# One block for the whole six-stage decoder program, x loaded by group, position bias made inside the first stage

**Profile.** The page is one execution under the profiler, slowest core; times in us unless marked ns, Lnnn a source line. Parts: engine busy times, 40 slices in busy tenths (PEclk is TensorE's granted clock), DMA queues, the critical chain, the costliest instruction groups (busy, mean ns, idle before and its releaser), DMA issues. The chain is left out here.

```text
span 1713.5 us, 39634 instructions
## 1 busy us (share of the span) xinstructions
PE 1534.7 (90%) x15207; PEld 1155.6 (67%) x15207; DVE 963.2 (56%) x2612; ACT 839.0 (49%) x1567; POOL 588.8 (34%) x583
## 2 busy tenths in 40 slices
PE   2989999995999969999976999985999999998998
PEld 2767777763666647777753666664888888886775
DVE  1234444434667745555534898875566667666314
ACT  1545555443666634333323777762655655553431
POOL 1344444423112100111104776752333434434024
PEclk8999999997999979999996999998999999998999
DMA  4700000000000039700000000000000000000233
GB/s 136 203 25 7 7 7 7 7 1 8 8 7 9 6 122 383 280 0 0 0 18 8 2 2 2 2 2 13 5 6 2 10 10 12 7 8 20 79 89 85
DMA packets 73330, 68.86 MB, mean 40 GB/s; under 512 B 19406, under 2 KB 52811, under 8 KB 73035
## 3 DMA queue, kind: packets, MB, share of 16 engines
q1 hardware_dynamic: 71114, 62.36, 11.4%
q0 software_dynamic: 2048, 4.20, 0.8%
HBM read 24.58 MB, written 41.96 MB: 39 GB/s over the span
## 5 line engine op out<-in xcount | busy, mean ns | idle before, releaser
L1136 ACT COPY s_pT<-bank 77x512 f32<-77x512 f32 (+1 forms) x256 | 139.7, 584 | 94.7 <-PE bank L1313 94.4
L1313 PE MATMUL bank<-ident,s_p 128*77 128x128 f32 (+1 forms) x1024 | 146.9, 283 | 22.8 <-ACT s_pT L1136 13.0
L1914 POOL TENSOR_TENSOR s_p<-s_p,s_inverse 128x616 f32<-128x616 f32 x64 | 78.3, 1229 | 228.2 <-DVE s_inverse L2037 228.2
L1483 ACT ACTIVATE s_hT<-bank,w_s_b 128x512 f32<-128x512 f32 x128 | 87.9, 687 | 139.3 <-PE bank L1596 137.8
L1313 PEld LDWEIGHTS bank<-ident,s_p 128*77 128x77 f32 (+1 forms) x1024 | 114.3, 146 | 59.0 <-issue 36.2
L1049 POOL TENSOR_TENSOR s_p<-s_p,s_peak 128x1024 f32<-128x1024 f32 x64 | 120.0, 1896 | 55.3 <-DVE s_peak L1196 55.3
L1604 PEld LDWEIGHTS bank<-w_s_w2T,s_hT 128*128 128x128 f32 x1024 | 122.5, 192 | 23.9 <-issue 16.3
L1604 PE MATMUL bank<-w_s_w2T,s_hT 128*128 128x128 f32 x1024 | 124.2, 276 | 0.0
L1596 PE MATMUL bank<-s_ln_xnT,w_s_w1T 128*128 128x512 f32 x256 | 122.2, 605 | 0.0
L1129 ACT ACTIVATE s_p<-s_p 128x616 f32<-128x616 f32 (+1 forms) x128 | 109.1, 883 | 19.1 <-POOL s_p L1049 15.5
L1562 DVE SCALAR_TENSOR_TENSOR s_total<-bank,s_combine,s_total 128x128 f32<-128x128 f32 x256 | 72.1, 344 | 71.8 <-PE bank L1604 70.4
(11 more groups left out here) (300 smaller groups left out, 3482.0 us busy)
## 6 DMA issues: line engine op xcount, KB each, us to landing
sorted_tokens<-s_zero SPq DMA_DIRECT2D x8, 4096.0 KB, 29.5
s_rows<-sorted_tokens SPq DMA_DIRECT2D x48, 64.0 KB, 1.8
routed_tokens<-s_routed SPq DMA_DIRECT2D x12, 256.0 KB, 2.3
w_s_gateup<-s_gateup SPq DMA_DIRECT2D x1, 2048.0 KB
out<-x_all SPq DMA_DIRECT2D x8, 256.0 KB, 2.7
s_ctxT<-ctxT SPq DMA_DIRECT2D x8, 154.0 KB, 2.1
s_ctx<-ctxT SPq DMA_DIRECT2D x8, 154.0 KB, 2.5
lam_scratch<-s_soft SPq DMA_DIRECT2D x8, 128.0 KB, 1.7
```

Source lines behind the costliest of these rows:

```text
L1136: nc.scalar.copy(pT[0:keys, b % 2, 4 * q:4 * q + 4, :].rearrange("m h t -> m (h t)"), bank[0:keys, flip_bank("p", b, q), :]).then_inc(drai ...
L1313: last = nc.tensor.transpose(bank[0:keys, into, j * T:(j + 1) * T], p[:, b % 2, 4 * q + j, :], core.ident[:, :])
L1483: nc.scalar.activation(hT[:, e % 2, c, :], bank[:, HIDDEN + k % 4, :], ACT.Gelu, bias=w.s3_b1[:, k:k + 1]).then_inc(hT_ready, 1)
L1914: nc.gpsimd.tensor_tensor(part, part, inverse[:, b % 2, heads].unsqueeze(2).to_broadcast([P, HU, M]), ALU.mult).then_inc(share_ready, 1)
```

**Old kernel.**

| what | value |
|---|---|
| time, median of 3 runs | 1717.79 us |
| profiled execution, own time | 1715.3 us |
| its span | 1713.5 us |
| PE busy | 1534.7 us, 90% of the span |
| DVE busy | 963.2 us, 56% |
| ACT busy | 839.0 us, 49% |
| POOL busy | 588.8 us, 34% |
| mean granted TensorE clock | 0.962 of full speed |

**Task.**

```python
def _L0_attn_ref(x, Wq, Wk, Wv, Wg, bg, Wdl, Lparam, Wo, ln_g, ln_b):
    ...
    g = -jax.nn.softplus(x @ Wg.T + bg)
    dl = (x @ Wdl.T).reshape(b, t, H, LV)
    lam = jax.nn.softplus(dl + Lparam[None, None])
    G = jnp.cumsum(g, axis=1)
    scores = jnp.einsum('bthd,bshd->bhts', q, k) * scale
    ...
    decay = jnp.exp(logdecay)                      # logdecay = G[t] - G[s], masked
    lamw = jnp.einsum('bthl,tsl->bhts', lam, lvl_oh)
    A = scores * decay * lamw
    y = jnp.einsum('bhts,bshd->bthd', A, v).reshape(b, t, H * HD)
    out = y @ Wo.T + x
    ...
def _L1_attn_ref(x, Wqkv, Wout, Wpos, coeffs):
    ...
    table = jax.vmap(_fir_fft, in_axes=(0, None))(coeffs, proto).T
    ...
    pos_feat = table[idx]                          # idx from |i - j|, no use of x
    pos_bias = jnp.einsum('ijf,hf->hij', pos_feat, Wpos)
    ...
    logits = jnp.einsum('bihd,bjhd->bhij', q, k) * scale + pos_bias[None]
    ...
x = x + _L0_attn_ref(_layernorm(x), ...)      # stage 1: 8 heads of 128, decay and dyadic levels
x = x + _L0_xattn_ref(_layernorm(x), ctx_1024, ...)   # stage 2: 16 heads of 8 on 77 keys
x = x + _L0_ffn_ref(_layernorm(x), ...)       # stage 3: 8 experts, top 2
x = x + _L1_attn_ref(_layernorm(x), ...)      # stage 4: 16 heads of 8 with pos_bias
x = x + _L1_xattn_ref(_layernorm(x), ctx_1024, ...)   # stage 5: 16 heads of 64 on 77 keys
x = x + _L1_ffn_ref(_layernorm(x), ...)       # stage 6: 16 experts, top 1, and a shared expert
```

**Change tried.** All stages now add their instructions to one block. Between stages each engine waits for itself on the last semaphore of the stage before (`x_to`, returned by every stage) and for its weights. Semaphores start from zero; those used in stages 1 and 2 are cleared by GpSimd in the first turn of stage 3 and used again from stage 4 on. `x` is loaded in 8 pieces of 4 batches: the first piece goes ahead of every weight, then the three small tensors that the first chain needs, and pieces 2 to 7 go after the first level exchange. The first chain runs before the fold instead of behind it, and the fold uses 5 banks in turn. The loads of the later stages' weights are spread over stage 1, behind one level exchange each. The position bias is made by three kinds of extra steps in stage 1 (`filters`, `head_bias`, `flip_bias`), with the copies out of PSUM on ScalarE where VectorE did them before, and with the folded weights' tiles of stage 1 as temporary storage. The diff below is cut, and shifts of indentation are left out of it.

```diff
-        self.local = ctx
-        self.fresh = []
+        self.block = None
+        self.credited = []
+        self.taken, self.cleared = [], []
+        self.set_back = ctx.enter_context(nc.semaphore("semaphores_set_back"))
+        self.passed = ctx.enter_context(nc.semaphore("set_back_passed"))
...
+    def wait_set_back(self, engine):
+
+        engine.wait_ge(self.set_back, 1)
+        engine.sem_inc(self.passed, 1)
+
     def semaphore(self, name):
 
-        s = self.local.enter_context(self.nc.semaphore(name))
-        self.fresh.append((s, CREDIT))
+        s = self.ctx.enter_context(self.nc.semaphore(name))
+        self.credited.append(s)
         return s
 
     def plain_semaphore(self, name):
 
-        s = self.local.enter_context(self.nc.semaphore(name))
-        self.fresh.append((s, 0))
-        return s
+        if self.cleared:
+            return self.cleared.pop()
+        self.taken.append(self.ctx.enter_context(self.nc.semaphore(name)))
+        return self.taken[-1]
...
-    def start_stage(self, weights_landed, count):
-
-        nc, fresh, self.fresh = self.nc, self.fresh, []
-        with nc.Block() as block:
-            @block.gpsimd
-            def _(pool):
-                for s, start in fresh:
-                    pool.sem_clear(s)
-                    if start:
-                        pool.sem_inc(s, start)
-
-            @block.sync
-            def _(sp):
-                sp.wait_ge(weights_landed, count)
...
-    w.s1_wq = w.load("s1", "w_s1_q", [P, H1, D], a["s1_wq"].rearrange(heads, s=P))
-    w.s1_wk = w.load("s1", "w_s1_k", [P, H1, D], a["s1_wk"].rearrange(heads, s=P))
-    w.s1_wv = w.load("s1", "w_s1_v", [P, H1, D], a["s1_wv"].rearrange(heads, s=P))
-    w.s1_woT = w.load("s1", "w_s1_oT", [P, H1, D], a["s1_woT"].rearrange(heads, s=P))
-    w.s1_small = w.load("s1", "w_s1_small", [P, SMALL], a["s1_small"])
-    w.s1_bias = w.load("s1", "w_s1_bias", [P, SMALL], a["s1_bias"].unsqueeze(0).to_broadcast([P, SMALL]))
+    w.s1_wq = w.load("s1_fold", "w_s1_q", [P, H1, D], a["s1_wq"].rearrange(heads, s=P))
+    w.s1_wk = w.load("s1_fold", "w_s1_k", [P, H1, D], a["s1_wk"].rearrange(heads, s=P))
+    w.s1_wv = w.load("s1_fold", "w_s1_v", [P, H1, D], a["s1_wv"].rearrange(heads, s=P))
+    w.s1_woT = w.load("s1_fold", "w_s1_oT", [P, H1, D], a["s1_woT"].rearrange(heads, s=P))
+    w.s1_small = w.load("s1_first", "w_s1_small", [P, SMALL], a["s1_small"])
+    w.s1_bias = w.load("s1_first", "w_s1_bias", [P, SMALL], a["s1_bias"].unsqueeze(0).to_broadcast([P, SMALL]))
...
+        FOLD, FOLDS = 2, 5
+        FILTERED, BY_HEAD, BIAS = 10, 11, 22
+        filtered = w.s1_wq[0:FILTERS, 0:2, :].rearrange("p k d -> p (k d)")[:, 0:SPAN]
+        by_head = w.s1_wk[0:H, 0:2, :].rearrange("p k d -> p (k d)")[:, 0:SPAN]
+        reversed_bias = (w.s1_wv, w.s1_woT)
...
+            if step == FILTERED:
+                take("filtered", 0)
+            if step == BY_HEAD:
+                take("by_head", 0)
+            if 0 <= step - BIAS < 4:
+                take("bias", step - BIAS)
...
+            def load_x(g):
+                if g >= 2:
+                    sp.wait_ge(x_landed[g % 2], g // 2 * 16)
+                sp.dma_start(core.x[:, g * G:(g + 1) * G, :],
+                             a["x"][g * G:(g + 1) * G, :, :].rearrange("n t d -> t n d")).then_inc(x_landed[g % 2], 16)
...
-                    if g == 0:
-                        w.start_loads(sp, lambda stage: stage != "s1")
...
+            def spread_bias():
+                sp.wait_ge(drained, place["by_head", 0] + 1)
+                sp.dma_start(bias_dram[:, :], by_head).then_inc(bias_spilled, 16)
+                sp.wait_ge(bias_spilled, 16)
+                for k in range(2):
+                    runs = bass.AP(bias_dram.tensor, k * H1 * SPAN, [[1, P], [SPAN, H1], [1, T]])
+                    sp.dma_start(reversed_bias[k][:, :, :], runs).then_inc(bias_landed, 16)
+
+            load_x(0)
+            w.start_loads(sp, lambda stage: stage == "s1_first")
+            load_x(1)
+            w.start_loads(sp, lambda stage: stage == "s1_fold")
+            w.start_loads(sp, lambda stage: stage == "s1")
+            load_constants(0)
+            load_constants(1)
+            rearrange_levels(0)
+            for g in range(2, GROUPS):
+                load_x(g)
+            w.start_loads(sp, lambda stage: stage == "bias")
+            rearrange_levels(1)
+            w.start_loads(sp, lambda stage: stage == "s2")
+            rearrange_levels(2)
+            w.start_loads(sp, lambda stage: stage == "s3")
+            rearrange_levels(3)
+            spread_bias()
+            w.start_loads(sp, lambda stage: stage == "s4")
+            rearrange_levels(4)
+            w.start_loads(sp, lambda stage: stage == "s5")
+            rearrange_levels(5)
+            w.start_loads(sp, lambda stage: stage == "s6")
+            rearrange_levels(6)
+            rearrange_levels(7)
...
+            def keep_filtered():
+                act.wait_ge(filled, place["filtered", 0] + 1)
+                act.wait_ge(fold_kept, H1)
+                nc.scalar.copy(filtered, bank[0:FILTERS, ring_bank("filtered", 0), 0:SPAN]).then_inc(drained, 1)
+
+            def keep_by_head():
+                act.wait_ge(filled, place["by_head", 0] + 1)
+                nc.scalar.copy(by_head, bank[0:H, ring_bank("by_head", 0), 0:SPAN]).then_inc(drained, 1)
+
+            def keep_bias(k):
+                act.wait_ge(filled, place["bias", k] + 1)
+                nc.scalar.copy(w.bias[:, 4 * k:4 * k + 4, :].rearrange("p h t -> p (h t)"),
+                               bank[:, ring_bank("bias", k), :]).then_inc(drained, 1)
...
-                    nc.vector.tensor_scalar(qk[:, h, :], bank[:, h, 0:D], float(D) ** -0.5, None, ALU.mult)
-                    nc.vector.tensor_copy(vo[:, h, :], bank[:, h, D:2 * D]).then_inc(fold_kept, 1)
+                into = FOLD + h % FOLDS
+                nc.vector.tensor_scalar(qk[:, h, :], bank[:, into, 0:D], float(D) ** -0.5, None, ALU.mult)
+                nc.vector.tensor_copy(vo[:, h, :], bank[:, into, D:2 * D]).then_inc(fold_kept, 1)
 
                 def moments_of(g):
+                if g == 0:
+                    dve.wait_ge(constants_ready, 2)
+                dve.wait_ge(x_landed[g % 2], (g // 2 + 1) * 16)
...
-                    if step == FIRST:
-                        for h in range(H1):
-                            fold_keep(h)
...
+                if step == SOFT:
+                    for h in range(H1):
+                        fold_keep(h)
...
                 def fold(h):
-                    nc.tensor.matmul(bank[:, h, 0:D], w.s1_wq[:, h, :], w.s1_wk[:, h, :], start=True, stop=True)
-                    nc.tensor.matmul(bank[:, h, D:2 * D], w.s1_wv[:, h, :], w.s1_woT[:, h, :], start=True,
+                into = FOLD + h % FOLDS
+                if h >= FOLDS:
+                    pe.wait_ge(fold_kept, h - FOLDS + 1)
+                nc.tensor.matmul(bank[:, into, 0:D], w.s1_wq[:, h, :], w.s1_wk[:, h, :], start=True, stop=True)
+                nc.tensor.matmul(bank[:, into, D:2 * D], w.s1_wv[:, h, :], w.s1_woT[:, h, :], start=True,
                                      stop=True).then_inc(fold_done, 1)
...
+            def filters():
+                into = fill("filtered", 0)
+                pe.wait_ge(w.landed["bias"], w.count["bias"])
+                nc.tensor.matmul(bank[0:FILTERS, into, 0:SPAN], w.coeffsT[:, :], w.ramp[:, :], start=True,
+                                 stop=True).then_inc(filled, 1)
+
+            def head_bias():
+                into = fill("by_head", 0)
+                pe.wait_ge(drained, place["filtered", 0] + 1)
+                nc.tensor.matmul(bank[0:H, into, 0:SPAN], w.wposT[:, :], filtered, start=True,
+                                 stop=True).then_inc(filled, 1)
+
+            def flip_bias(k):
+                into = fill("bias", k)
+                pe.wait_ge(bias_landed, 32)
+                half, first = k // 2, 4 * (k % 2)
+                nc.tensor.matmul(bank[:, into, :], w.flip[:, :],
+                                 reversed_bias[half][:, first:first + 4, :].rearrange("p h t -> p (h t)"), start=True,
+                                 stop=True).then_inc(filled, 1)
+
                 for step in range(FIRST, LAST):
                     if 0 <= step < BATCH:
                     if group_at(step, SOFT) is not None:
                         sums_of(group_at(step, SOFT))
+                if step == SOFT:
+                    pe.wait_ge(w.landed["s1_fold"], w.count["s1_fold"])
+                    for h in range(H1):
+                        fold(h)
+                    pe.wait_ge(fold_kept, H1)
+                if step == FILTERED:
+                    filters()
+                if step == BY_HEAD:
+                    head_bias()
+                if 0 <= step - BIAS < 4:
+                    flip_bias(step - BIAS)
+
+        def x_to(engine):
```

(221 more changed lines are left out.)

2802 lines of the change are left out of this document (1361 added, 1441 removed).

**After the run.** Change in run time: -3.4%.

The changed kernel takes 1660.28 us (median of 4 runs, 1658.21 to 1661.29) against 1717.63 us (4 runs, 1716.95 to 1718.96). The ratio is 0.966, with a 95% interval of 0.9648 to 0.9673. The direction was forecast, but 57 us went and not 42.5, and the time lies 1.7 us under the range.

A forecast was written before the change was run, and what follows sets the result against it. TensorE is 90% busy, so mainly its standstills at the start and at stage hand-overs can go. Start 12.5, level exchange 5, boundaries 10 and bias 15 sum to 42.5 us: 1717.8 to 1675, range 1662 to 1690.

The forecast's parts named there:

- The start: Start of stage 1: first norm near 5 us, first level product about 37 instead of 49.59; 12 to 13 us off.
- The level exchange: Stage 1: the level product's 5.9 us wait, with the second group's exchange queued behind later weights' loads; about 5 us off.
- The strongest counter-case: Stage 1: level exchanges and folding weights queue behind loads on SyncE, eight waits of 6 us, 1723 us; chance of slower 0.02.
- The boundaries: Hand-overs between stages and inside stage 5: one takes 2.6 us, a plain wait keeps 0.3; 10 us off, some partly hidden.
- five places: The hand-overs into stages 2, 3, 5, inside 5 and into 6, together 10 us off.
- The fifth place: The hand-over inside stage 5, one of five that together give 10 us; no size of its own.
- The bias: GpSimd's 21.63 us idle into stage 4 falls to 1.9, 19.7 off; bias matmuls add 4.5 in stage 1; 15 net.

**Why the prediction was wrong.**

**The outcome and its main causes.** The change took 57 us off a kernel in which TensorE was already busy 90% of the time, from places where TensorE stood still or ran at the half clock. The largest part is the start, where the first level product of stage 1 (the matmul of `s_level` with `w_band`) came at 27.50 us instead of 49.59. It came earlier mostly because the first norm no longer waited for the loads of stage 1 and all of x: with those loads put back in their old order in the changed kernel, the time rose by 16.1 us to 1676.43, with the first norm at 20.38 us instead of 3.79. The bias off the serial path is the second (with it made between stages 3 and 4 again, in one block, the time rose by 11.6 us to 1671.87). The spread weight loads show 8.3 us by the sixth batch's level product. The last part is that semaphores are no longer cleared between stages. In the kernel before, GpSimd clears 209 of them one by one, 0.07 us each, 14.6 us in all, and no computing engine is busy meanwhile. These 14.6 us lie partly in the parts already named: 36 clears stand at the start and 32 around the bias. No run took the clearing away by itself.

**The start: right mechanism, size wrong, 12.5 us forecast and 22.1 measured.** This term alone was off by 9.6 us, and it is the step that failed. The forecast put the first norm near 5 us, and it came at 3.79. It then added the old chain of 16 us (first norm to cumulative sums), the old fold of 6.3 (the matmuls that fold the weights) and the old rest of 10 (up to the level product) one behind the other, 32.3 us. The changed kernel needed 23.7: 12.2 for the chain (3.79 to 15.94), 5.0 for the fold (to 20.93) and 6.6 for the rest (to 27.50). In the kernel before, chain and fold ran at the same time, both from 23.58 us, and the 16 us of the old chain already held 4 us in which VectorE made the fold's copies first, so this part of the fold was counted twice; with the fold moved and nothing else, the chain took 12.0 (23.60 to 35.60). The fold took 1.3 us less because its matmul pairs, 0.43 us apart at first and 0.22 later, changed to the faster step 5.2 us after the fold's start before and 3.1 us after it in the changed kernel. The old rest of 10 us ran in part at the half clock, 1.2 GHz, which was granted from 32.2 to 45.9 us: TensorE had waited 2.42 us behind the fold, and waited 2.75 us again at 36 to 39 us. The query product took 3.58 us there and 1.95 in the changed kernel, and the wait just ahead of that product 1.99 us there and 0.58 in the changed kernel. With nothing but the fold moved behind the chain in the kernel before, norm to level product took 24.3 us instead of 26.0 and the time fell from 1717.75 to 1714.22 (2.6 us by the ratio, 0.8 to 4.1), where the forecast's way of adding would have made it rise by 6.3. So the order of chain and fold was itself a small gain and not a cost.

**The level exchange: right mechanism, size off by 3.3 us, 5 forecast and 8.3 measured.** A wait of 5.9 us went, as forecast. The forecast had nothing for the clock, and the other 2.4 us were the half clock that came with the wait: before, the level product that ended the wait took 3.79 us instead of 2.05, and the product of `s_v` with `s_aT` behind it 2.65 instead of 1.95, with the clock at 0.50 from 93.7 to 100.5 us. The cause is the order on SyncE. Before, it issued later weights from 44.49 to 86 us, and the second group's spill of levels to DRAM stood behind them at 85.99. With all later weights issued together in the changed kernel, behind the pieces of x, TensorE waited 14.07 us at that product and the time was 1675.43, 15.2 us more.

The Trainium skill, in "DMA: Bandwidth & Descriptors", section "Issuing engines are not separate DMA queues", says that DMAs issued by different engines share the same 16 DMA engines, and that issuing from several saves only the sequencer's time, "which is usually small relative to the DMA itself". Here SyncE was taken up with issuing for 41.5 us, for as long as the transfers ran (237 GB/s from 50 to 87 us), so the issuing was not small beside them. A second issuing engine for the levels was not tried, so how much of the wait it would have saved is open.

**The strongest counter-case did not come.** The fear was that the level exchanges queue behind the spread loads in each group, 6 us each, for 1723 us. In the changed kernel no wait for the level operand is over 0.3 us. The mechanism is real, as the 14.07 us show, but one exchange stands ahead of each batch of weights, and a group takes about 42 us, so each load is long issued when the next spill is due.

**The boundaries: size near in part by luck, cause not the one implied.** Forecast were 10 us for five places, a part of them taken as hidden. What the 54 us between the two traces leave for them is 8.4: 53.9 less 22.1, 8.3 and 20.1, with the 5.0 of the bias given back. Read place by place it is more: into stages 2, 3, 5 and 6 the hand-overs took 15.6 us together before (2.59, 3.39, 5.95 and 3.62) and 2.1 after, 13.4 less. Some 5.0 us were lost again inside stages 2 to 6, nearly 4 of them after the start of stage 5; why stays open. The fifth place, inside stage 5, shows 0.2 us. The forecast spoke of blocks and plain waits. With six blocks but no clearing, the time was 1662.74, 2.5 us over the one block by the medians and 3.9 by the ratios, which is hardly clear of the noise, and the five hand-overs took 0.3 to 0.8 us more each, 2.3 together. The rest was mostly GpSimd clearing semaphores at 0.07 us each while all other engines stood: 28 clears fill 2.0 of the 2.59 us into stage 2, and the 141 clears at the four places 10.9 of the 15.6. The changed kernel clears 69, at 609 to 614 us, while TensorE works in stage 3 and GpSimd has nothing else to do.

**The bias: right.** Forecast were 19.7 us off and 4.5 back. Measured were 20.1 off between the last addition of stage 3 and the norm of stage 4, and 5.0 back in stage 1, where TensorE is busy 99% of the time (90 to 350 us). With the bias taken out of stage 1 again those 5.0 us were gone. The 4.5 had been an estimate without a working, so that it came near is partly luck. With the bias made between stages 3 and 4 in one block that place took 18.2 us, so 16.8 of the 20.1 were the bias's own serial chain and 3.2 were block ends and clearing.

**The clock.** The Trainium skill, in "TensorE: Matmul & The Clock Gate", section "What's actually happening", says of the array's clock: "the default state is throttled, and activity releases the throttle". The traces agree: the granted clock was 0.50 after the waits of 2.42, 5.9 and 14.07 us named above. In the changed kernel the first matmuls of the fold take 0.63 us a pair and the later ones 0.39, and the granted clock is 1.00 from 18.8 us, some way into the fold, to 366.9, near the end of stage 1.

**What the measured time adds.** The forecast's 42.5 us with the misses of its four terms (9.6 and 3.3 more, 1.6 less, 0.1 more) make the 53.9 us between the two traces. The medians are 57.3 apart. The profiled execution of the kernel before, 1715.3 us, was faster than its four timed runs, and that of the changed kernel, 1661.3, was the slowest of its four; the kernel before ranged from 1714.26 to 1720.25 us over 13 later runs, so these 3 us are within its spread. The point, 1675, was 15 us too high: 12.9 of that are the two terms that were sized too small, and the rest is these 3 us less the 1.6 of the boundaries.

**What to carry to other kernels.**

When a serial chain and a block of independent matmuls ran interleaved, don't add their old durations: the chain's length holds its waits on the other, and durations read at the half clock shrink when the waits go. Look at what engines do in the gap between two blocks beyond the block end itself; clearing 28 semaphores one by one cost 2 us while everything stood, and a block end 0.3 to 0.8. On a queue that issues in order, put a small exchange that the next stage waits for ahead of bulk loads, and load first what the first chain reads: the independent matmuls behind it then fill the time in which the rest lands, and they then come just before steady work, where the clock that they raised is kept, and not before waits.

**What the runs showed of the hardware that was not expected.**

- A block end alone cost little: into stage 2, 0.43 us from the last addition to the next norm with it and 0.04 without it; five of them cost 2.3 us in the trace of the kernel with six blocks.
- A semaphore clear on GpSimd took 0.07 us from one to the next (28 in 1.95 us, 36 in 2.5 us), and cannot be seen in the busy times of the profile.
- The position of a wait decided its price. The same chain waits (2.75 us for the rates) stand in both orders; behind the fold they brought 13.7 us of half clock, ahead of it none once the fold had raised the clock. A wait of 14.07 us was followed by 5 more us at the half clock, and the kernel lost 2.5 us more by the next level product than by the one that had waited (94.34 less 77.85, 16.5 us late, against 81.43 less 67.42, 14.0).
